# Two row maxima from one difference product, a smaller copy of the sums, and semaphores cleared in the next program

## The chip, the cores and the metric

The kernel runs on one core of one Trainium2 chip. The metric is device time in microseconds (us). The engines are TensorE (PE in the profile, with its weight loads as PEld), VectorE (DVE), ScalarE (ACT), GpSimd (POOL) and SyncE (SP, which here only issues DMAs). The kernel before takes 1731.61 us (median of three runs, 1728.04 to 1735.49).

## What is computed

The whole chain is: an attention block over x of shape (4, 1024, 128) with 16 heads of 8 dimensions, a residual and layer norm; then two layers of a local attention and a gated feed-forward block; then a second attention block with a Taylor softmax and a feed-forward block with integer weights. The change touches mainly the first block:

```python
q = split_heads(embedding @ Wq + bq)      # (4, 16, 1024, 8)
k = split_heads(embedding @ Wk + bk)
v = split_heads(embedding @ Wv + bv)
scores = jnp.einsum('bhqd,bhkd->bhqk', q, k) / np.sqrt(8)
attn = jax.nn.softmax(scores, axis=-1)    # over 1024 keys
av = jnp.einsum('bhqk,bhkd->bhqd', attn, v)
out = av.transpose(0, 2, 1, 3).reshape(b, s, e) @ Wo + bo
```

The softmax needs the maximum of every query's 1024 scores. The kernel forms that maximum from a product of its own, ahead of the scores that it exponentiates.

## The kernel before

The kernel is a row of programs in one launch, each between barriers of all engines: projection (`phase_l0_project`), heads (`phase_l0_heads`), the two local layers (`phase_layers`), the second attention (the mixer, `phase_l1_attention`), and the last feed-forward block (`phase_ffn`).

**The heads program.** Queries and keys are kept as three bf16 parts each, and six pairs of parts stacked on 48 partitions give a product of full precision. Batches 0 and 1 lie on partitions 0 to 63 ("group 0"), batches 2 and 3 on partitions 64 to 127 ("group 1"). The work is cut in 32 *units*: one head and one half of the queries (512), for all four batches. A unit has eight *steps* g (one block of 128 keys each), numbered 0 to 7, and a step has two *half-steps* k = 0 and 1. In half-step k TensorE issues, for the current unit, two score products of group k (`hd_pS`, L951), and between them two products for the maxima of a later unit (`hd_pX`, L935, called *cross products* here); then eight products with the values for an earlier step (`hd_pO`, L968). So the order of a half-step is score, cross, score, cross, values.

**The maxima.** A *row* of this stream is one batch and 128 queries, 16 rows a unit; its 1024 keys are two cross products of 512 keys. `ROW_ORDER` alternates the groups: an even row lies in group 1, an odd one in group 0. `score_and_cross` takes row + k in half-step k, so a cross product never stands in the group of the scores around it. A cross product fills one of three PSUM banks (`RING = 3`); VectorE takes its maximum over 512 keys (`hd_top`, L1101), 32 of them a unit, and the bank is free again. `bank()` makes TensorE wait until the maximum that used the bank last is done. After the 32nd, `fold` (L1106) reduces them to 16 and negates. GpSimd splits that in two bf16 terms, TensorE turns them (L942, once a unit, after step 5), ScalarE copies them (L1051) and SyncE stores them by four DMAs into the operand of the scores (L826). So the exponential (`hd_E`, L1069, two a step) needs no bias. The stream runs 22 rows ahead: a unit's steps 5, 6 and 7 carry rows 0 to 5 of the unit after next, its steps 0 to 4 rows 6 to 15 of the next one.

**Other work of a unit.** In step 1 ScalarE copies the sums of the unit before (`hd_O`, L1044), and TensorE waits for that before it starts new sums; after step 2 TensorE turns them (L978) into a bank of the ring, ScalarE copies that (`hd_OS`, L1057, 128x512) and GpSimd divides. SyncE loads the queries and keys of the head after next (L814, 12 DMAs each) between the two stores of the negated maxima.

**Semaphores.** Each program's semaphores are cleared behind it by `Scope.clear` (L94 to L96): a barrier of all engines, the clear on GpSimd, another barrier. Behind the local layers two such clears stand one after the other (heads, layers), behind the mixer one.

## Time and profile before

| | us |
|---|---|
| median of three runs | 1731.61 |
| the profiled execution, its own time | 1729.86 |
| its span, first to last instruction | 1728.1 |
| outside the span | 1.8 |

| stage | from and to, us |
|---|---|
| projection | 0 to 53 |
| heads, up to the first scores | 53 to 93 |
| heads, 32 units | 93 to 750 |
| tail of the heads, start of the layers | 750 to 782 |
| two local layers | 782 to 1479 |
| mixer | 1482 to 1646 |
| last feed-forward block | 1648 to 1728 |

Over the span TensorE is busy 91%, VectorE 81%, ScalarE 69%, GpSimd 46%. A matmul's recorded end is modelled, so TensorE's busy share says little; the distance between the starts of two matmuls says more. VectorE and ScalarE start an instruction before the last one has ended where nothing is waited for, so the mean duration is longer than the distance from one start to the next. TensorE's granted clock is 1.00 from 110 us to the end of the units.

### The profile page before, as it was taken

To read this page: it belongs to the slowest core of one execution; us is meant where nothing else is said; L and a number is where in the kernel's file an instruction comes from. 1 tells how busy PE (TensorE), PEld (TensorE's weight loads), DVE (VectorE), ACT (ScalarE), POOL (GpSimd) and SP (SyncE) were. 2 spreads that over 40 slices of the span, in tenths; PEclk is the share of its full clock that TensorE was granted. 3 is DMA by queue.
4 is the path that set the end of the run, shared out by engine and by line. 5 is a ranking of instruction groups with operands and counts; after the bars stand their busy time and mean duration, and the time that the engine had idled before them with its cause. 6 is when DMAs were issued, how large, how long until landed. Compare 5 with 4: busy or idle time off the path is not lost. (4 is left out here: it accounts for less than half of the span.)

```text
span 1728.1 us, 41224 instructions
## 1 busy us (share of the span) xinstructions
PE 1574.9 (91%) x14986; PEld 806.7 (47%) x14986; DVE 1393.2 (81%) x2949; ACT 1187.2 (69%) x2461; POOL 787.9 (46%) x605
## 2 busy tenths in 40 slices
PE   6499999999999999968999998999999989699887
PEld 4122223223223232244777775667777755344454
DVE  6799999999999999646999996689999968343355
ACT  5168888888888888865788784267888744555421
POOL 4211111112221114247888882288888825644301
PEclk9589999999999999988999999999999999999999
DMA  5203111000000000111223222322232222000001
GB/s 166 75 20 129 34 36 38 20 20 20 21 20 20 21 22 17 49 51 39 59 57 83 61 54 62 80 53 62 57 92 62 55 57 66 1 1 2 1 18 32
DMA packets 124384, 79.14 MB, mean 46 GB/s; under 512 B 50594, under 2 KB 110940, under 8 KB 123932
## 3 DMA queue, kind: packets, MB, share of 16 engines
q1 hardware_dynamic: 122796, 75.44, 16.4%
q8 instruction: 120, 1.97, 0.5%
q10 hardware_dynamic: 1392, 1.12, 0.2%
q14 instruction: 76, 0.62, 0.1%
HBM read 42.82 MB, written 16.79 MB: 34 GB/s over the span
## 5 line engine op out<-in xcount | busy, mean ns | idle before, releaser
L1101 DVE TENSOR_REDUCE hd_top<-hd_pX 128x1 f32<-128x512 f32 x1024 | 623.6, 680 | 32.8 <-PE hd_pX L935 32.8
L1069 ACT ACTIVATE hd_E<-hd_pS 128x1024 f32<-128x1024 f32 x512 | 524.7, 1025 | 82.1 <-PE hd_pS L951 59.9
L935 PE MATMUL hd_pX<-l_K,l_Q 48*128 48x512 bf16 x1024 | 342.3, 396 | 26.1 <-DMA l_Q<-q_parts 21.5
L968 PE MATMUL hd_pO<-hd_E,l_V 128*32 128x256 f32 x4096 | 327.6, 392 | 18.0 <-ACT hd_O L1044 18.0
L951 PE MATMUL hd_pS<-l_Q,l_K 50*128 50x512 bf16 x1024 | 310.5, 384 | 3.0 <-DMA l_Q<-hd_negp 2.0
L883 POOL TENSOR_TENSOR hd_inv<-hd_OS,hd_minus 128x16 f32<-128x16 f32 x31 | 90.0, 2902 | 443.4 <-ACT hd_OS L1057 430.8
L1815 POOL TENSOR_TENSOR w_inv<-w_ss,w_mhalf 128x16 f32<-128x16 f32 x64 | 186.4, 2913 | 0.0
L1710 ACT ACTIVATE w_pS<-w_pS,w_nb 128x128 f32<-128x128 f32 x512 | 178.5, 365 | 6.5 <-DVE w_nb L1901 4.7
L1804 POOL TENSOR_TENSOR w_C<-w_C,w_N 128x1024 f32<-128x1024 f32 x64 | 151.0, 2360 | 61.3 <-DVE w_N L1875 61.0
L968 PEld LDWEIGHTS hd_pO<-hd_E,l_V 128*32 128x32 f32 x4096 | 81.7, 108 | 171.3 <-issue 124.7
L951 PEld LDWEIGHTS hd_pS<-l_Q,l_K 50*128 50x128 bf16 x1024 | 59.0, 94 | 197.8 <-issue 184.7
L1717 ACT COPY w_ET<-w_pS 128x512 f32<-128x512 f32 x128 | 75.3, 590 | 97.9 <-PE w_pS L1545 97.3
L935 PEld LDWEIGHTS hd_pX<-l_K,l_Q 48*128 48x128 bf16 x1024 | 87.6, 93 | 106.8 <-DVE hd_top L1101 69.9
L1502 PE MATMUL w_pQK<-early_wqkv,early_rows 128*128 128x512 f32 x256 | 124.4, 609 | 11.6 <-PEq L800 6.4
L1810 POOL TENSOR_TENSOR w_C<-w_C,w_inv 128x1024 f32<-128x1024 f32 x64 | 121.8, 1903 | 5.0
L1710 ACT ACTIVATION_READ_ACCUMULATOR w_pS<-w_pS,w_nb 128x1 f32 x512 | 118.1, 231 | 0.0
L1872 DVE TENSOR_TENSOR w_C<-w_pQK,early_tab 128x512 f32<-128x512 f32 x128 | 87.2, 681 | 21.4 <-ACT w_SQ L1688 20.8
L1875 DVE TENSOR_TENSOR w_N<-w_pQK,early_tab 128x256 f32<-128x256 f32 x256 | 95.2, 413 | 0.0
L1910 DVE TENSOR_TENSOR w_E<-w_pS,w_rec 128x512 f32<-128x512 f32 x128 | 88.4, 691 | 4.4
L1560 PEld LDWEIGHTS w_pO<-w_ET,w_VA 128*64 128x64 f32 x1024 | 58.6, 137 | 58.7 <-issue 56.4
L1901 DVE TENSOR_REDUCE w_nb<-w_pS 128x8 f32<-128x1024 f32 x64 | 78.1, 1221 | 9.6 <-PE w_pS L1537 4.6
L1567 PEld LDWEIGHTS w_pO<-early_lwo,w_OT 128*128 128x128 f32 x512 | 66.6, 191 | 34.1 <-ACT w_OT L1703 20.2
(290 smaller groups left out, 2785.0 us busy)
## 6 DMA issues: line engine op xcount, KB each, us to landing
w_VA<-w_V SPq DMA_DIRECT2D x127, 128.0 KB, 2.3
l_Q<-q_parts SPq DMA_DIRECT2D x192, 32.0 KB
l_K<-k_parts SPq DMA_DIRECT2D x168, 32.0 KB
m<-early_rows SPq DMA_DIRECT2D x64, 64.0 KB, 1.7
f_H<-m SPq DMA_DIRECT2D x32, 128.0 KB, 2.7
f_X<-m SPq DMA_DIRECT2D x16, 256.0 KB, 3.0
q_parts<-pj_ptq SPq DMA_DIRECT2D x8, 384.0 KB, 2.5
k_parts<-pj_ptk SPq DMA_DIRECT2D x8, 384.0 KB, 2.5
```

Of the source, the lines that this page charges most:

```text
L883: nc.gpsimd.tensor_tensor(inv[:, :, :], sums[:, :, :, HD], power, ALU.pow).then_inc(inverted, 1)
L935: nc.tensor.matmul(px[:, :], Q[m.j][rows, m.z, b, t * P:(t + 1) * P], K[m.j][rows, b, k * 512:(k + 1) * 512], start=True, stop=True).then_ ...
L951: last = nc.tensor.matmul(pS[k][:, b, :], K[n.j][rows, b, g * P:(g + 1) * P], Q[n.j][rows, n.z, b, :], start=True, stop=True)
L968: last = nc.tensor.matmul(pO[VW * b:VW * b + VW, cols], V[n.j][:, b * NT + g, :], E[g % SLOTS][:, b, cols], start=(g == 0 and half == 0), ...
L1069: nc.scalar.activation(E[g % SLOTS][:, 2 * k:2 * k + 2, :], pS[k][:, :, :], ACT.Exp).then_inc(exped[k], 1)
L1101: nc.vector.tensor_reduce(top2[m.z][:, ROW_ORDER[q], k:k + 1], pX[slot][:, :], AX.X, ALU.max).then_inc(topped, 1)
L1502: last = nc.tensor.matmul(pQK[:, z, :], HT[:, t.turn, :], t.wqkv[:, z * INNER:(z + 1) * INNER], start=True, stop=True)
L1710: last = nc.scalar.activation(pS[t.u][:, r, p, :], pS[t.u][:, r, p, :], ACT.Exp, bias=nb[:, t.u, i:i + 1], accum_out=tot[:, i:i + 1])
L1804: nc.gpsimd.tensor_tensor(C[:, t.u, :, :], C[:, t.u, :, :], N[:, t.u, :, :], ALU.add).then_inc(added, 1)
L1810: nc.gpsimd.tensor_tensor(c, c, over_heads(inv[:, :]), ALU.mult).then_inc(rotated, 1)
L1815: nc.gpsimd.tensor_tensor(inv[:, :], ss[:, :], mhalf[:, :], ALU.pow).then_inc(inv_ready, 1)
L1875: last = nc.vector.tensor_tensor(sin[:, :, mine], src[:, :, other], ts[:, :, mine].broadcast_to([P, WH, half_d]), ALU.mult)
```

## The change

1. **One pass for two maxima.** For two rows of each unit (rows 3 and 7 of its 16; 5 and 7 in the first unit) the two passes over the two halves of the keys become one. For a query q and keys a of the first half and b of the second, max(q.a, q.b) = q.b + relu(q.(a - b)). The key difference a - b of batch 0 is made once by GpSimd in the projection program, split in three bf16 parts and stored (`d_parts`); SyncE loads it for each head (six DMAs more, `load_d`). TensorE multiplies q with the difference instead of with the first half (`"lift"`), ScalarE writes its relu to SBUF (`lead`), and VectorE adds that to the second half's product and takes the maximum in one `tensor_tensor_reduce` (`"pair"`).
2. **The order within such a pair of rows.** The difference product is issued first, then the two products of the row before it, then the second half: (row + 1, first), (row, first), (row, second), (row + 1, second).
3. **The copy of the turned sums** takes 9 of each 32 columns (128x144 for 128x512).
4. **Clears.** The two clears behind the layers and the one behind the mixer are gone. GpSimd clears a program's semaphores within the next program, with no barrier. To make room, two pairs of semaphores of the layers (`inverted`, `scaled`) become one each with counts of both.

```diff
+    def release(self):
+
+        self.signals.pop_all()
+        self.nc.clear_and_free_semaphores(self.handles)
...
+                    if j + 1 == len(K):
+                        for half in range(2):
+                            pool.wait_ge(taken["k"][half], 1)
+                        nc.gpsimd.tensor_tensor(DF, F["k"][:, 0, :], F["k"][:, 1, :], ALU.subtract).then_inc(differed, T // CH // 2)
...
+                pool.wait_ge(differed, T // CH // 2)
+                su = Step(pool, d_step, 4, 0)
+                su.then_wait(nc.gpsimd.tensor_copy(DP[0], DF))
+                su.then_wait(nc.gpsimd.tensor_tensor(DR, DF, DP[0], ALU.subtract))
+                su.then_wait(nc.gpsimd.tensor_copy(DP[1], DR))
+                su.done(nc.gpsimd.tensor_tensor(DP[2], DR, DP[1], ALU.subtract))
+                su.end()
...
-        OS = s.sb("OS", [P, HQ])
+        OS = s.sb("OS", [P, QT, B, HW])
+        lead = kept.mixer_in["HT"]
+        pairs = kept.mixer_in["N"][:, 0].rearrange("p t d -> p (t d)")
...
+        def lifted_rows(m):
+
+            return (5, 7) if m.n == 0 else (3, 7)
+
+        def row_pair(m, row):
+
+            if row + 1 in lifted_rows(m):
+                return [(row + 1, 0, "lift"), (row, 0, "top"), (row, 1, "top"), (row + 1, 1, "pair")]
+            return [(row + r, k, "top") for r in range(2) for k in range(2)]
+
...
+            def load_d(eng, h, j, sem):
+
+                for band, parts in enumerate(PART_PAIRS):
+                    eng.dma_start(KD[j % 2][band * HD:band * HD + HD, :], d_parts[parts[1], bass.ds(h * HD, HD), :]).then_inc(sem, 16)
...
+                    load_d(sp, h, j, loaded[j])
...
+                def bank(kind, m=None):
+
+                    slot, held = banks.take(kind, m)
+                    if held is None:
+                        return pX[slot]
+                    what, last = held
+                    if what in ("top", "pair"):
+                        pe.wait_ge(topped, last)
+                    elif what == "lift":
+                        pe.wait_ge(lifted, last)
+                    elif what == "neg":
+                        pe.wait_ge(neg_split[last.z], last.h + 1)
+                    else:
+                        pe.wait_ge(o_taken, last.n + 1)
                     return pX[slot]
 
-                def cross(m, q, k):
+                def cross(m, q, k, kind):
 
                     r, i = divmod(ROW_ORDER[q], GB * QT)
                     b, t = divmod(i, QT)
                     rows = slice(GROUP_ROWS * r, GROUP_ROWS * r + BANDS)
                     if m.z == 0 and q == 0 and k == 0:
-                        pe.wait_ge(loaded[m.j], LOADS * (m.round + 1))
-                    px = bank("top", TOPS * m.n + 2 * q + k)
-                    nc.tensor.matmul(px[:, :], Q[m.j][rows, m.z, b, t * P:(t + 1) * P],
-                                     K[m.j][rows, b, k * 512:(k + 1) * 512], start=True, stop=True).then_inc(crossed, 1)
-
...
-                            cross(m, row + k, b)
+                            cross(m, *items[2 * k + b])
...
-                    nc.scalar.copy(OS[:, :], pX[slot][:, :]).then_inc(o_taken, 1)
...
+                    turned = pX[slot][:, :].rearrange("p (t b c) -> p t b c", t=QT, b=B)[:, :, :, 0:HW]
+                    nc.scalar.copy(OS[:, :, :, :], turned).then_inc(o_taken, 1)
...
+                def lift_rows(m, row):
+
+                    for q, k, kind in row_pair(m, row):
+                        slot, _ = banks.take(kind)
+                        if kind == "lift":
+                            act.wait_ge(crossed, banks.crosses)
+                            if banks.lifts > 2:
+                                act.wait_ge(topped, banks.paired[banks.lifts - 3])
+                            nc.scalar.activation(lead[:, banks.lifts % 2, :], pX[slot][:, :], ACT.Relu).then_inc(lifted, 1)
...
                 def unit(n, before, after, after2):
                     for g in range(NT):
+                        m, row = in_stream(g, after, after2)
+                        if m.exists():
+                            lift_rows(m, row)
                         act.wait_ge(summed[g % SLOTS], (NT // SLOTS) * n.n + g // SLOTS)
...
-                def top(m, q):
-                    if q == 0:
+                def top(m, q, k, kind):
+                    if q == 0 and k == 0:
                         dve.wait_ge(folded[m.z], m.h)
-                    for k in range(2):
-                        slot, _, _ = banks.take()
-                        dve.wait_ge(crossed, TOPS * m.n + 2 * q + k + 1)
-                        nc.vector.tensor_reduce(top2[m.z][:, ROW_ORDER[q], k:k + 1], pX[slot][:, :], AX.X, ALU.max).then_inc(topped, 1)
+                    slot, _ = banks.take(kind)
+                    if kind == "lift":
+                        return
+                    dve.wait_ge(crossed, banks.crosses)
+                    best = top2[m.z][:, ROW_ORDER[q], k:k + 1]
+                    if kind == "pair":
+                        dve.wait_ge(lifted, banks.lifts)
+                        nc.vector.tensor_tensor_reduce(pairs, pX[slot][:, :], lead[:, banks.lifts % 2, :], 1.0, LEAST, ALU.add, ALU.max, best)\
+                            .then_inc(topped, 1)
+                    else:
+                        nc.vector.tensor_reduce(best, pX[slot][:, :], AX.X, ALU.max).then_inc(topped, 1)
...
-    exped, inverted, scaled, e_turned, et_ready = (s.sems(n) for n in "exped inverted scaled e_turned et_ready".split())
+    exped, e_turned, et_ready = (s.sems(n) for n in "exped e_turned et_ready".split())
+    inverted, scaled = s.sem("inverted"), s.sem("scaled")
...
-                pe.wait_ge(scaled[r], t.k + 1)
+                pe.wait_ge(scaled, 2 * t.k + r + 1)
...
             feed.halves(pool)
+            ended.release()
...
+                    if n == 2:
+                        ended.release()
...
-            phase_layers(nc, room, layers, kept, start, landed, feed, pad, into_mixer)
-            heads.signals.close()
-            layers.signals.close()
+            phase_layers(nc, room, layers, kept, start, landed, feed, pad, into_mixer, heads)
...
-            mixer.signals.close()
```

**TensorE, first unit, step 6.** These rows stand in TensorE's queue around the unit's sixth step, before the change. `hd_pS` is a score product, `hd_pX` a cross product (`l_K` the keys, `l_Q` the queries), `hd_pO` the products with the values.

```order
L968 MATMUL hd_pO<-hd_E,l_V 32x256 x4
L951 MATMUL hd_pS<-l_Q,l_K 128x512
L935 MATMUL hd_pX<-l_K,l_Q 128x512
L951 MATMUL hd_pS<-l_Q,l_K 128x512
L935 MATMUL hd_pX<-l_K,l_Q 128x512
L968 MATMUL hd_pO<-hd_E,l_V 32x256 x4
```

And the same half-step after it (`l_D` is the key difference):

```order
L1030 MATMUL hd_pO<-hd_E,l_V 32x256 x4
L1013 MATMUL hd_pS<-l_Q,l_K 128x512
L999 MATMUL hd_pX<-l_D,l_Q 128x512
L1013 MATMUL hd_pS<-l_Q,l_K 128x512
L999 MATMUL hd_pX<-l_K,l_Q 128x512
L1030 MATMUL hd_pO<-hd_E,l_V 32x256 x4
```

The number of products is the same. What no name shows is the group: row + 1 is odd, so the difference product of half-step 0 lies on partitions 0 to 47, as the scores of half-step 0 do (0 to 49). In half-step 1 the first cross product is now the second half of the even row, in group 1, as that half-step's scores are. Before, all four lay in the other group than their scores; now two of the four do.

**VectorE, one unit.** Before, from one fold (`hd_neg`) to the next:

```order
L1106 TENSOR_REDUCE hd_neg<-hd_top_0 128x16
L1101 TENSOR_REDUCE hd_top_1<-hd_pX 128x1 x32
L1106 TENSOR_REDUCE hd_neg<-hd_top_1 128x16
```

After (`ISA` is the pair pass in its two instructions; `kept_HT` holds the relu, `kept_N` takes the unused sums):

```order
L1180 TENSOR_REDUCE hd_top_0<-hd_pX 128x1 x6
L1177 ISA kept_N,hd_top_0<-hd_pX,kept_HT 128x512
L1177 ISA hd_top_0 128x1
L1180 TENSOR_REDUCE hd_top_0<-hd_pX 128x1 x6
```

Thirty-two maxima become 6, a pair pass, 6, a pair pass and 16. A pair pass is an instruction over 128x512 with two inputs and one that writes 128x1.

**ScalarE, from the copy of the turned sums on.** After the change:

```order
L1120 COPY hd_OS<-hd_pX 128x144
L1140 ACTIVATE hd_E<-hd_pS 128x1024 x6
L1113 CAST hd_negp<-hd_pX 32x128
L1130 ACTIVATE kept_HT<-hd_pX 128x512
L1140 ACTIVATE hd_E<-hd_pS 128x1024 x4
L1130 ACTIVATE kept_HT<-hd_pX 128x512
```

The two L1130 rows are new: a relu ahead of the exponentials of step 6 and one ahead of those of step 0.

## Rows read from the trace of the kernel before

**Rows 1.** Busy time by window, the steady part of the heads program.

```profile
core 0: us, PE busy (x) PEld busy (x) DVE busy (x) ACT busy (x) POOL busy (x), PEclk, DMA share, GB/s
176.00:720.00 544.00, 525.91 (x5271) 162.80 (x5268) 523.52 (x883) 471.02 (x509) 121.64 (x160) 1.00 0.08 23
```

**Rows 2.** Timeline of VectorE, one unit from fold to fold.

```profile
415.06 0.19 DVE L1106 TENSOR_REDUCE hd_neg<-hd_top 128x16 f32<-128x32 f32 x1
415.16 3.67 DVE L1101 TENSOR_REDUCE hd_top<-hd_pX 128x1 f32<-128x512 f32 x6
419.01 8.46 DVE L1101 TENSOR_REDUCE hd_top<-hd_pX 128x1 f32<-128x512 f32 x14 [0.18 <-PE hd_pX L935]
427.69 2.48 DVE L1101 TENSOR_REDUCE hd_top<-hd_pX 128x1 f32<-128x512 f32 x4 [0.22 <-PE hd_pX L935]
430.49 4.87 DVE L1101 TENSOR_REDUCE hd_top<-hd_pX 128x1 f32<-128x512 f32 x8 [0.32 <-PE hd_pX L935]
435.40 0.19 DVE L1106 TENSOR_REDUCE hd_neg<-hd_top 128x16 f32<-128x32 f32 x1
```

**Rows 3.** Timeline of TensorE: steps 6, 7, 0 and 1 begin at 417.00, 419.69, 421.90, 424.23.

```profile
417.00 0.39 PE L951 MATMUL hd_pS<-l_Q,l_K 50*128 50x512 bf16 x1
...
417.23 0.38 PE L951 MATMUL hd_pS<-l_Q,l_K 50*128 50x512 bf16 x1
417.69 0.39 PE L935 MATMUL hd_pX<-l_K,l_Q 48*128 48x512 bf16 x1
...
418.58 0.39 PE L951 MATMUL hd_pS<-l_Q,l_K 50*128 50x512 bf16 x1
...
419.69 0.39 PE L951 MATMUL hd_pS<-l_Q,l_K 50*128 50x512 bf16 x1
...
421.90 0.39 PE L951 MATMUL hd_pS<-l_Q,l_K 50*128 50x512 bf16 x1
421.90 0.39 PE L935 MATMUL hd_pX<-l_K,l_Q 48*128 48x512 bf16 x1
422.12 0.38 PE L951 MATMUL hd_pS<-l_Q,l_K 50*128 50x512 bf16 x1
...
424.23 0.39 PE L951 MATMUL hd_pS<-l_Q,l_K 50*128 50x512 bf16 x1
...
426.68 0.64 PE L968 MATMUL hd_pO<-hd_E,l_V 128*32 128x256 f32 x8 [0.56 <-ACT hd_O L1044]
```

**Rows 4.** Timeline of TensorE in the last unit, which has no cross products.

```profile
741.19 0.60 PE L951 MATMUL hd_pS<-l_Q,l_K 50*128 50x512 bf16 x2
...
742.29 0.60 PE L951 MATMUL hd_pS<-l_Q,l_K 50*128 50x512 bf16 x2
```

**Rows 5.** Groups of instructions: busy us, mean ns of one, idle before.

```profile
L1101 DVE TENSOR_REDUCE hd_top<-hd_pX 128x1 f32<-128x512 f32 x1024 | 623.6, 680 | 32.8 <-PE hd_pX L935 32.8
L1710 ACT ACTIVATION_READ_ACCUMULATOR w_pS<-w_pS,w_nb 128x1 f32 x512 | 118.1, 231 | 0.0
L1872 DVE TENSOR_TENSOR w_C<-w_pQK,early_tab 128x512 f32<-128x512 f32 x128 | 87.2, 681 | 21.4 <-ACT w_SQ L1688 20.8
L1901 DVE TENSOR_REDUCE w_nb<-w_pS 128x8 f32<-128x1024 f32 x64 | 78.1, 1221 | 9.6 <-PE w_pS L1537 4.6
L1908 DVE RECIPROCAL w_rec<-w_tot 128x4 f32<-128x4 f32 x128 | 21.4, 167 | 4.1 <-ACT w_pS L1710 4.1
L1044 ACT COPY hd_O<-hd_pO 128x512 f32<-128x512 f32 x32 | 18.5, 580 | 0.9 <-PE hd_pO L968 0.9
```

**Rows 6.** Timeline of SyncE's DMA issues in the same unit.

```profile
410.11 4.76 SPq L814 DMA_DIRECT2D l_K<-k_parts  x12
417.39 23.03 SPq L826 DMA_DIRECT2D l_Q<-hd_negp  x8
```

**Rows 7.** Block-end barriers (L1387, L2437) by line: durations, start.

```profile
L1387 PEldq EVENT_SEMAPHORE  x1: 51/51/51, 1478.9 to 1478.9; - x1
...
L2437 PEldq EVENT_SEMAPHORE  x1: 51/51/51, 1646.3 to 1646.3; - x1
```

**Rows 8.** Timeline: first work behind the clears, mixer and last block.

```profile
1481.59 2.05 PE L2504 MATMUL la_pM<-kept_HT,kept_wqkv 128*128 128x512 f32 x2 [8.77 <-PEq L96]
...
1647.50 0.10 POOL L2156 MEMSET f_halves<- 128x4 f32 x1 [3.62 <-POOLq L96]
```

More of the change, by code:

```diff
@@ L479, in _ @@
                         store(i - 1, j)
+                sp.wait_ge(d_step, 4)
+                for part in range(3):
+                    sp.dma_start(d_parts[part], DP[part]).then_inc(d_stored, 16)
                 for j in range(2):
                     store(TURNS - 1, j)
+                sp.wait_ge(d_stored, 16 * 3)
                 for j in range(2):
@@ L843, in head @@
                         kept.load(sp, a, h)
-                for h in range(2):
-                    load(sp, h, h, Q, q_parts, 0)
+                load(sp, 0, 0, Q, q_parts, 0)
+                load_d(sp, 0, 0, first_d)
+                load(sp, 1, 1, Q, q_parts, 0)
+                load_d(sp, 1, 1, loaded[1])
                 store_neg(0, 0, 0)
@@ L979, in close @@
                     last.then_inc(o_turned, 1)
-                    turned[1] = n
                 for m, rows in ((Unit(0), ROWS), (Unit(1), AHEAD - ROWS)):
-                    for q in range(rows):
-                        for k in range(2):
-                            cross(m, q, k)
-                        if m.n == 0 and q >= ROWS - 8 and q % 2:
-                            n = (q - ROWS + 8) // 2
+                    for row in range(0, rows, 2):
+                        for item in row_pair(m, row):
+                            cross(m, *item)
+                        if m.n == 0 and row >= ROWS - 8:
+                            n = (row - ROWS + 8) // 2
                             kept.turn_rows(pe, n // 2, n % 2, pS[n // 2][:, n % 2, :])
@@ L1019, in _ @@
                 pT = tail.banks(banks.at % RING)
-                pe.wait_ge(topped, TOPS * UNITS)
+                pe.wait_ge(topped, banks.tops)
+                pe.wait_ge(lifted, banks.lifts)
                 pe.wait_ge(o_taken, UNITS - 1)
@@ L1049, in take_neg @@
                         act.wait_ge(neg_stored[m.z], NEGS * m.h)
-                    slot, _, _ = banks.take("neg")
+                    slot, _ = banks.take("neg", m)
                     nc.scalar.copy(negp[m.z][:, :], pX[slot][0:MAX_ROWS * ROWS, 0:P]).then_inc(neg_split[m.z], 1)
@@ L1119, in unit @@
                         if m.exists():
-                            for q in range(row, row + 2):
-                                top(m, q)
+                            for item in row_pair(m, row):
+                                top(m, *item)
                         if g == FOLD_AT and after.exists():
@@ L1124, in unit @@
                         if g == TURN_AT and after.exists():
-                            banks.take("neg")
+                            banks.take("neg", after)
                         if g == CLOSE_AT and not n.is_first():
-                            banks.take("out")
+                            banks.take("out", before)
                 units(unit)
@@ L2489, in _ @@
                     step(b)
+                ended.release()
             @block.tensor
@@ L2771, in build @@
             start = LocalStart(nc, layers, kept, pad["xa"])
-            phase_l0_heads(nc, heads, kept, a, q_parts, k_parts, v_all, attn, operands, tokens["xa"], landed, start)
+            phase_l0_heads(nc, heads, kept, a, q_parts, k_parts, d_parts, v_all, attn, operands, tokens["xa"], landed, start)
         with ExitStack() as rooms:
```

134 lines of the change are left out of this document (75 added, 59 removed).

## The prediction, made before the changed kernel ran

> **What bounds the kernel now.** I read the busy time by window first: in 544 us of the heads program VectorE is busy 523.52, TensorE 525.91, ScalarE 471.02 [rows 1]. The units are 38% of the span, and the change lies in them, so the loop decides. Its period is the distance between two folds, 435.40 - 415.06 = 20.34 us a unit [rows 2]. Fourteen maxima take 8.46 us with the last one's 0.68 [rows 2, 5], so a maximum takes (8.46 - 0.68) / 13 = 0.598 where it waits for nothing. Thirty-two of them and 0.10 for the fold are 19.24. The other 1.10 are three waits for TensorE (0.18, 0.22, 0.32 [rows 2]), the tails that no next maximum overlaps, and smaller rests.
>
> Then TensorE. A half-step that waits for nothing is 419.69 - 418.58 = 1.11 us [rows 3]; in the last unit, without cross products, it is (742.29 - 741.19) = 1.10 [rows 4]. So cross products cost TensorE nothing today. The reason stands in the starts: score 421.90, cross 421.90, next score 422.12 [rows 3]. A score and a cross product of the other partition half start together, and the next score 0.22 later. Two scores of the same half, with nothing between them, start 0.22 apart as well (0.60 for both less 0.38 for one [rows 3, 4]). Products on the same partitions queue; those on different halves don't.
>
> TensorE's own unit is 16 x 1.11, and it also turns the sums, turns the negated maxima and waits 0.56 for ScalarE's copy of the sums [rows 3], which brings it over 19 too. Neither engine has the unit alone: each is late at its own places, and only three banks lie between them. What counts is where TensorE waits for a bank. In step 6 a cross product starts at 417.69, 0.46 after the score ahead of it: VectorE is behind. Step 7 takes 421.90 - 419.69 = 2.21, no wait. Step 0 takes 424.23 - 421.90 = 2.33, a wait of 0.11 [rows 3]. In steps 1 and 2 it is VectorE that waits, 0.22 and 0.32.
>
> **VectorE's part.** Two maxima of a lifted step become one pair pass: an instruction over 128x512 with two inputs, and one that writes 128x1. The trace has no such pass. Its nearest rows: a two-input operation from PSUM and SBUF over 512 columns, 0.68 (L1872), and the shortest small operation shown here in numbers, 0.17 (L1908) [rows 5]: I take 0.85. Below, the second one costs nothing: 0.68. Above, the pass runs at half speed, like a pass over 1024 columns, 1.22 (L1901), and its read takes ScalarE's 0.23 (L1710): 1.45. A lifted step is then 2 x 0.598 + 0.85 = 2.05 for VectorE instead of 2.39, 0.34 less, 0.69 a unit, 21 us over 31 units.
>
> I count that gain at almost nothing. Steps 6 and 0 are the lifted ones. After step 6 TensorE doesn't wait in step 7, and after step 0 VectorE is the one that waits in steps 1 and 2: what it saves there makes these waits longer. The maxima that TensorE waits for, those of steps 3 to 5 and the first half of 6, start from an empty queue after the wait in step 2, before and after the change. What can be had is the 0.11 of step 0.
>
> [...]
>
> **TensorE's part.** The number of products stays, but in a lifted step two of four cross products stand in the half of their scores. Half-step 0: score, difference product on the same partitions 0.22 later, score 0.22 after that, and the next cross product beside it. The half-step grows from 1.11 to 1.33. Half-step 1: the first cross product is queued behind its score in the same way, again 0.22. Now by step.
>
> - Step 0: two half-steps of 1.33 are 2.66, against 2.33 now: +0.33.
> - Step 6: the first half-step already waits 0.46 for a bank, which covers its 0.22; the second doesn't: +0.22.
> - Step 7: VectorE gets step 6's second half-step 0.22 late and its pair pass is 0.25 longer than a maximum, so it is 0.47 later than today while TensorE is 0.22 later. TensorE led by two maxima less some 0.1 there; the last cross product of step 7 waits: +0.17.
>
> That is 0.72 a unit: 31 x 0.33 for step 0 and 30 x 0.39 for steps 6 and 7 are 21.9 us, in round numbers +22.
>
> [...]
>
> **What lies beside other work.** ScalarE gets two passes over 128x512 a unit, 0.58 each as its copy (L1044 [rows 5]), and the copy of the turned sums shrinks to 144 columns. It is idle 13% of the time, 2.7 us a unit [rows 1]; a relu delays an exponential by up to 0.6 less what ScalarE is ahead, and the scores that wait for that exponential come a whole step, 2.2 us, later. I take 0; if that cover is gone, it is at most 1.16 a unit. SyncE issues six DMAs more a head. Twelve of the keys' took 4.76, so six take 2.4 and end at 410.11 + 4.76 + 2.38 = 417.25, just ahead of the store of the maxima that is queued behind them, at 417.39 [rows 6]. The store has been followed by the scores that wait for it, and a longer unit gives it more room: 0. GpSimd's five operations and the three stores in the projection program lie beside work that VectorE bounds: 0. In the start of the heads program, where one maximum follows the other, two pairs save 2 x 0.34; six more DMAs stand ahead of the second head's queries, which nothing waits for yet: -0.5, between -1 and +2. The merged semaphores of the layers wait for the same events: 0.
>
> **Clears.** From the release of the layers' barrier at 1478.9 to the first product of the mixer at 1481.59 are 2.7 us, behind the mixer 1647.50 - 1646.3 = 1.2 [rows 7, 8]. All engines stand still in that. A tenth remains each time between a release and the first instruction: -3.7. The clears themselves now stand in GpSimd's queue where it has nothing due.
>
> **Sum.** +21.9 - 0.5 - 3.7 = +17.7 us. The profiled execution took 1729.86, which makes 1747.6; the median of the runs is 1.75 higher, so 1749.
>
> **Rivals.**
>
> - *The products of one half don't cost TensorE anything* (the array runs them together, or TensorE had that time). For it: TensorE's ends are modelled, and it idles in places. Against: the 0.22 between two scores. Then the unit loses only waits: 0.11 in step 0 and about as much in step 6, 31 x 0.2 = 6, with 4.2 from the rest: 1721. It decides from where the lifted steps lengthen a unit by less than 4.2 / 31 = 0.14 us; below that the kernel is faster. If all of VectorE's 21 us counted, 1706.
> - *The pair pass is dear.* For it: two instructions, the second of which needs the first one's end. Each 0.1 that it is longer makes the wait in step 7 as much longer, 30 x 0.1 = 3 us. At 1.25 that is +12: 1761; at 1.45 +18: 1767.
> - *ScalarE becomes the wait.* The relu stands in front of the exponentials of step 0, and the copy that TensorE awaits in step 1 comes after them. If half a relu arrives there, 0.3 x 31 = 9: 1759. Against: step 0 is longer for TensorE too.
> - *It nearly cancels*: the two half-steps cost half of what I count, because the waits for banks move into them: +11 - 4: 1739.
>
> **Chances.** My forecast 0.62; the products cost nothing 0.12; a dear pair pass 0.12; ScalarE 0.05; nearly cancelled 0.09. A measurement of this kernel can tell about 0.5%, 8.7 us, from no change. Faster by more than that is the first rival, 0.12; within 0.5% the last one, 0.09; slower the other three, 0.79. The forecast's own range, with the pass between 0.68 and 1.1, is 1744 to 1757. For eight in ten I go from 1728 to 1766.
>
> **What would show it.** In the changed profile the period from fold to fold should be 21.05. In steps 6 and 0 the second score of a half-step should start 0.44 after the first; if it starts 0.22 after it, the first rival holds. VectorE's idle time before the maxima should grow from 33 to more than 60 us, its busy time fall. The two passes' durations are there to read. The first product of the mixer should follow the barrier within 0.2. Wrong it would be above all if the period is below 20.34.

## The result, and the profile after

The changed kernel takes 1744.01 us (median of four runs, 1742.76 to 1747.22), the kernel before 1732.89 in the same series. The ratio is 1.008, 95% interval 1.0052 to 1.0108: slower, by 0.8%. The profiled execution took 1743.27, 13.4 more than that of before; the prediction had +17.7.

The first table cuts both traces at the same events.

| stretch (start of first work to start of next), us | before | after | difference |
|---|---|---|---|
| projection, up to the first load of the heads | 53.16 | 58.17 | +5.01 |
| to the first cross product | 10.46 | 10.84 | +0.38 |
| to the first score | 29.73 | 28.56 | -1.17 |
| first score to last score, 32 units | 651.37 | 666.51 | +15.14 |
| to the layers' first product | 33.39 | 33.76 | +0.37 |
| layers, to the mixer's first product | 703.48 | 699.89 | -3.59 |
| mixer, to the last block's first product | 166.10 | 163.19 | -2.91 |
| last block | 80.37 | 80.55 | +0.17 |

**The units.** First the busy time by window of the changed kernel, with the columns of [rows 1]: VectorE is busy 36 us less in the same 544, ScalarE 5 more, TensorE the same.

```profile
176.00:720.00 544.00, 524.56 (x5134) 162.92 (x5126) 487.35 (x861) 475.98 (x547) 116.45 (x157) 1.00 0.09 24
```

```profile
L1180 DVE TENSOR_REDUCE hd_top<-hd_pX 128x1 f32<-128x512 f32 x896 | 561.7, 684 | 75.5 <-PE hd_pX L999 72.5
...
L1177 DVE CUSTOM_DVE_ANT_0 kept_N<-hd_pX,kept_HT 128x512 f32<-128x512 f32 x64 | 43.6, 681 | 0.0
...
L1130 ACT ACTIVATE kept_HT<-hd_pX 128x512 f32<-128x512 f32 x64 | 38.2, 598 | 26.1 <-PE hd_pX L999 15.0 <-DVE hd_top L1180 8.7
```

Now VectorE's timeline from fold to fold (start, us, line, operation, waits in brackets), which answers to [rows 2].

```profile
405.71 0.19 DVE L1185 TENSOR_REDUCE hd_neg<-hd_top 128x16 f32<-128x32 f32 x1
405.82 2.47 DVE L1180 TENSOR_REDUCE hd_top<-hd_pX 128x1 f32<-128x512 f32 x4
408.77 0.69 DVE L1180 TENSOR_REDUCE hd_top<-hd_pX 128x1 f32<-128x512 f32 x1 [0.48 <-PE hd_pX L999]
409.88 0.69 DVE L1180 TENSOR_REDUCE hd_top<-hd_pX 128x1 f32<-128x512 f32 x1 [0.41 <-PE hd_pX L999]
410.49 0.68 DVE L1177 CUSTOM_DVE_ANT_0 kept_N<-hd_pX,kept_HT 128x512 f32<-128x512 f32 x1
411.09 0.08 DVE L1177 DVE_READ_ACCUMULATOR2_ANT hd_top<- 128x1 f32 x1
411.09 3.27 DVE L1180 TENSOR_REDUCE hd_top<-hd_pX 128x1 f32<-128x512 f32 x5
414.74 0.69 DVE L1180 TENSOR_REDUCE hd_top<-hd_pX 128x1 f32<-128x512 f32 x1 [0.38 <-PE hd_pX L999]
...
426.59 0.19 DVE L1185 TENSOR_REDUCE hd_neg<-hd_top 128x16 f32<-128x32 f32 x1
```

The period is 20.88, not 20.34. The next pass starts 0.60 after a pair pass (410.49, 411.09), as after a maximum; the read of 0.08 starts with it. What VectorE saves comes back as waits for TensorE's products, in the brackets.

TensorE's timeline of step 0 shows why:

```profile
412.77 0.39 PE L1013 MATMUL hd_pS<-l_Q,l_K 50*128 50x512 bf16 x1
413.00 0.38 PE L999 MATMUL hd_pX<-l_D,l_Q 48*128 48x512 bf16 x1
413.03 0.39 PE L999 MATMUL hd_pX<-l_K,l_Q 48*128 48x512 bf16 x1
413.22 0.38 PE L1013 MATMUL hd_pS<-l_Q,l_K 50*128 50x512 bf16 x1
...
414.10 0.39 PE L1013 MATMUL hd_pS<-l_Q,l_K 50*128 50x512 bf16 x1
...
414.54 0.38 PE L1013 MATMUL hd_pS<-l_Q,l_K 50*128 50x512 bf16 x1
...
415.42 0.39 PE L1013 MATMUL hd_pS<-l_Q,l_K 50*128 50x512 bf16 x1
```

The difference product starts 0.23 behind the score of its half, the next score 0.22 behind that: the two scores are 0.45 and 0.44 apart, where they were 0.22 [rows 3], and the half-steps 1.33 and 1.32.

The six DMAs end just in time (SyncE's timeline): the store of the maxima follows at 428.92, 0.25 after them and 0.28 after the start of the copy it waits for.

```profile
420.73 5.38 SPq L868 DMA_DIRECT2D l_K<-k_parts  x12
426.29 2.38 SPq L853 DMA_DIRECT2D l_D<-d_parts  x6
428.92 1.42 SPq L880 DMA_DIRECT2D l_Q<-hd_negp  x2
```

**The projection.** VectorE's timeline, a piece of it, and GpSimd's beside it:

```profile
17.64 0.90 DVE L556 TENSOR_TENSOR pj_R<-pj_fq,pj_ptq 128x512 f32<-128x512 f32 x1
18.57 4.08 DVE L557 CAST pj_ptq<-pj_R 128x512 bf16<-128x512 f32 x1
22.68 0.69 DVE L558 TENSOR_TENSOR pj_ptq<-pj_R,pj_ptq 128x512 bf16<-128x512 f32 x1
23.40 0.98 DVE L556 TENSOR_TENSOR pj_R<-pj_fk,pj_ptk 128x512 f32<-128x512 f32 x1
24.41 1.26 DVE L557 CAST pj_ptk<-pj_R 128x512 bf16<-128x512 f32 x1
```

```profile
16.21 1.77 POOL L574 TENSOR_TENSOR kept_cast<-pj_fk 128x512 f32<-128x512 f32 x1 [2.27 <-ACT pj_ptk L542]
17.93 1.80 POOL L575 MEMSET l_K<- 128x2048 bf16 x1
19.67 1.80 POOL L576 MEMSET l_Q<- 128x2048 bf16 x1
21.42 0.94 POOL L577 MEMSET l_V<- 128x1024 f32 x1
...
23.92 1.47 POOL L584 TENSOR_TENSOR kept_cast<-kept_cast,l_D 128x512 f32<-128x512 f32 x1
```

GpSimd waits for its subtraction (L574), and that pushes the three clears behind it from 13.9 to 17.9 us. VectorE's conversion to bf16 starts under the first and ends 0.3 after the last: 4.08 us. The same conversion of before, and the first one of before, which began under one clear of GpSimd (to 13.05) and ended 0.28 after the next (to 13.94):

```profile
12.75 1.47 DVE L542 CAST pj_ptq<-pj_R 128x512 bf16<-128x512 f32 x1
...
18.47 0.69 DVE L542 CAST pj_ptq<-pj_R 128x512 bf16<-128x512 f32 x1
```

VectorE bounds this program: its last operation there ends at 49.98 before and at 54.99 after, 5.01 later, and the first load follows 3.18 behind it in both.

**The clears.** Release of the barrier behind the layers (by line), and the first product behind it (timeline): 0.1 apart, where [rows 7, 8] had 2.7. Behind the mixer, the release and the first work: less than 0.1 apart, where they were 1.2.

```profile
L1471 ACTq EVENT_SEMAPHORE  x1: 17/17/17, 1497.6 to 1497.6; - x1
```

```profile
1497.73 1.19 PE L2592 MATMUL la_pM<-kept_HT,kept_wqkv 128*128 128x512 f32 x1 [5.92 <-PEq L1471]
```

```profile
L2524 ACTq EVENT_SEMAPHORE  x1: 17/17/17, 1660.7 to 1660.7; - x1
```

```profile
1660.73 0.10 POOL L2241 MEMSET f_halves<- 128x4 f32 x1 [2.47 <-POOLq L2524]
```

From the last work ahead of such a barrier to TensorE's first product behind it are 2.92 and 1.62 us before, 0.31 and 0.47 in the changed kernel: 3.76 less.

### The profile page after: what moved, and what is told of

The parts are those of the page before. It is cut to its first block and busy times, and to the rows that moved or that the text cites. A ratio compares the mean times of both kernels' runs of the same rounds, so it can differ in the third digit from the quotient of the medians.

```text
span 1741.5 us, 41536 instructions
## 1 busy us (share of the span) xinstructions
PE 1587.0 (91%) x14986; PEld 811.8 (47%) x14986; DVE 1369.1 (79%) x2951; ACT 1209.3 (69%) x2525; POOL 793.1 (46%) x610
## 5 line engine op out<-in xcount | busy, mean ns | idle before, releaser
L1180 DVE TENSOR_REDUCE hd_top<-hd_pX 128x1 f32<-128x512 f32 x896 | 561.7, 684 | 75.5 <-PE hd_pX L999 72.5
L999 PE MATMUL hd_pX<-l_K,l_Q 48*128 48x512 bf16 x960 | 311.2, 394 | 24.0 <-DMA l_Q<-q_parts 21.9
L1013 PE MATMUL hd_pS<-l_Q,l_K 50*128 50x512 bf16 x1024 | 329.7, 384 | 1.8 <-ACT hd_E L1140 1.4
L1013 PEld LDWEIGHTS hd_pS<-l_Q,l_K 50*128 50x128 bf16 x1024 | 66.1, 94 | 209.5 <-issue 183.0
L999 PEld LDWEIGHTS hd_pX<-l_K,l_Q 48*128 48x128 bf16 x960 | 78.0, 93 | 80.4 <-DVE hd_top L1180 43.6
```

Source lines behind the costliest of these rows:

```text
L999: nc.tensor.matmul(px[:, :], Q[m.j][rows, m.z, b, t * P:(t + 1) * P], keys, start=True, stop=True).then_inc(crossed, 1)
L1013: last = nc.tensor.matmul(pS[k][:, b, :], K[n.j][rows, b, g * P:(g + 1) * P], Q[n.j][rows, n.z, b, :], start=True, stop=True)
L1180: nc.vector.tensor_reduce(best, pX[slot][:, :], AX.X, ALU.max).then_inc(topped, 1)
```

## Experiments

All times below are us. The period is the median distance of two folds; the steps are medians over 30 units, from the starts of their scores.

| kernel | step 0 | 1 | 2 | 3 | 4 | 5 | 6 | 7 | period |
|---|---|---|---|---|---|---|---|---|---|
| before | 2.33 | 3.03 | 2.80 | 2.21 | 2.24 | 2.82 | 2.68 | 2.21 | 20.34 |
| changed | 2.65 | 3.03 | 2.80 | 2.21 | 2.24 | 2.83 | 2.90 | 2.21 | 20.88 |
| e2, no lift | 2.34 | 3.03 | 2.80 | 2.21 | 2.25 | 2.83 | 2.69 | 2.21 | 20.35 |
| e3, order alone | 2.65 | 3.03 | 2.80 | 2.21 | 2.25 | 2.83 | 2.90 | 2.21 | 20.88 |
| e5, other half | 2.39 | 3.02 | 2.80 | 2.21 | 2.25 | 2.83 | 2.69 | 2.31 | 20.50 |
| e6, a step ahead | 2.26 | 3.03 | 2.80 | 2.21 | 2.25 | 2.83 | 2.57 | 2.21 | 20.16 |
| e8, four rows | 3.09 | 3.02 | 2.80 | 2.21 | 2.25 | 2.83 | 3.06 | 2.21 | 21.48 |
| e9, rows 11, 15 | 2.34 | 3.03 | 2.80 | 2.21 | 2.21 | 2.69 | 2.68 | 2.21 | 20.18 |
| e11, rows 9, 15 | 2.33 | 3.03 | 2.80 | 2.21 | 2.21 | 2.69 | 2.62 | 2.21 | 20.11 |

**e1: the clears alone.** The kernel before with the `release` calls and the merged semaphores of the diff, at the diff's places:

```
-            heads.signals.close()
-            layers.signals.close()
...
+            ended.release()
```

> The kernel before with the late clears alone (and the merged semaphores of the layers); heads and projection unchanged. Theory: the barriers go, 2.6 us behind the layers and 1.1 behind the mixer, -3.7 us, 1726 for a profiled execution against 1729.9. In the changed kernel the layers came out 3.6 and the mixer 2.9 us shorter, 6.5 in all; if the 2.8 beyond 3.7 belong to the clears too, 1723.4 here. Rival: the clears on GpSimd delay its own work in the next program and give part back: between 0 and -2.

Measured: 1727.64 (10 runs) against 1730.27, ratio 0.9981, interval 0.9963 to 1.0000, so -3.3 us by the ratio. The -3.7 and the rival's 0 to -2 both lie in that interval; only the -6.5 lies at its edge. The trace decides between them: from the last work ahead of the two barriers to the first product behind them the idle stretches are 0.31 and 0.47, as in the changed kernel, 3.76 less than before, and they are that in all twelve experiments to 0.01. In the same trace layers and mixer as a whole are 1.95 and 0.90 shorter, 0.9 less than the clears alone give. The other 2.8 us that the changed kernel had there don't come with the clears: over the twelve experiments the layers take 699.2 to 701.9 and the mixer 163.2 to 166.5, with the clears late in all of them. Much of the mixer's spread goes with TensorE's granted clock: 0.96 where it took 163.2 (the changed kernel and e11), 0.93 where it took 165.2 (e1, e4), 0.95 before (166.1, of which the clears are 1.2); e12, with 166.5 at 0.94, doesn't fit. For the layers, at 0.98 in every trace, the cause of 2.7 us of spread stays open.

**e2: nothing lifted.**

```
-            return (5, 7) if m.n == 0 else (3, 7)
+            return ()
```

> The changed kernel with no row lifted: 32 plain maxima a unit in the order of before, no difference products, no relus, no pair passes. The loads of the key difference, the narrow copy of the sums, the projection's extra work and the late clears stay. Theory (the order of the products makes the unit longer): the period of a unit is 20.34 again, 0.54 less, -16.5 us over the units, +1.2 in the start of the heads: about 1728. Rival 1 (the six DMAs more a head, or what stands behind them, make the unit longer): the period stays near 20.88, 1744. Both leave the projection at 58.3.

Measured: period 20.35, units 652.60 us, 1732.45, ratio 1.0007 (0.9989 to 1.0025). The projection stayed long (58.20). So loads, narrow copy and late clears are not what makes a unit longer. The total is 4 above the expected 1728, since layers and mixer were 3.4 longer than in the changed kernel.

**e3: the order of the changed kernel, with plain products.** As e2, and in the lifted steps:

```
+            if row + 1 in ((5, 7) if m.n == 0 else (3, 7)):
+                return [(row + 1, 0, "top"), (row, 0, "top"), (row, 1, "top"), (row + 1, 1, "top")]
```

> As the kernel without lifted rows, but in the two steps that were lifted the four plain cross products stand in the changed kernel's order, so that two of the four stand in the partition half of their scores. Nothing is saved on VectorE, ScalarE has no relu. Theory (products of one half queue, 0.22 each, 0.32 in step 0 and 0.21 in step 6): the period is at least 20.34 + 0.53 = 20.87, up to 21.1 if VectorE, which now has all 32 maxima, is late in step 7; 1744 to 1751. Rival (the relus before the exponentials or the pair passes make the unit longer, not the order): 20.34, as without lifted rows, 1728.

Measured: period 20.88, every step as in the changed kernel, 1747.69, ratio 1.0092 (1.0072 to 1.0112). VectorE's timeline, with all 32 maxima:

```profile
406.36 0.19 DVE L1187 TENSOR_REDUCE hd_neg<-hd_top 128x16 f32<-128x32 f32 x1
406.46 3.77 DVE L1182 TENSOR_REDUCE hd_top<-hd_pX 128x1 f32<-128x512 f32 x6
...
427.26 0.19 DVE L1187 TENSOR_REDUCE hd_neg<-hd_top 128x16 f32<-128x32 f32 x1
```

This settles two things. The order of the products alone costs the 0.54 us of a unit, without a relu, a pair pass or a difference. And in that order lifting itself, two passes less for VectorE and two relus more for ScalarE, changes no step: what it saves is worth nothing.

**e4: GpSimd's clears of the fourth buffers on VectorE.**

```
             def _(dve):
+                Q, K, V, _ = operands
+                nc.vector.memset(K[-1][:, :, :], 1.0)
+                nc.vector.memset(Q[-1][:, :, :, :], 0.0)
+                nc.vector.memset(V[-1][:, :, :], 0.0).then_inc(cleared, 1)
                 dve.wait_ge(weights_in, 16 * 7)
```

GpSimd clears three buffers instead of four, and its subtraction stands behind those clears.

> The changed kernel with the clearing of the fourth buffers of keys, queries and values moved from GpSimd to VectorE, which does it at the start of the projection while it waits for its first input; GpSimd then has nothing left to clear when it subtracts. Theory (GpSimd's clears of 17.9 to 22.9 us held up VectorE's conversion, 4.08 instead of 0.43 to 0.69): no conversion over 1.5 us, the first load of the values starts at 54 to 55.5 instead of 58.35, -3 to -4 us, 1740. Rival (ScalarE's wait for the subtraction, or the three stores, made the projection longer): it stays at 58 or grows, since the subtraction comes no earlier: 1743.

Measured: the first load starts at 55.64, 2.53 earlier. The longest conversion is 1.26. In the trace the clears take VectorE from 1.2 to 5.2 us, where it idles. The total, 1744.83, ratio 1.0076 (1.0057 to 1.0095), doesn't tell 2.5 us from none; the traces do: with GpSimd's clears where the changed kernel has them the first load came at 57.28 to 58.89 in five of them (the changed kernel, e2, e3, e5, e6), without them at 55.45 to 55.73 in three (e4, e7, e8). The 2.48 us that stay lie beside GpSimd's five operations (17.1 to 23.3): VectorE's two-input operations take up to 1.53 there instead of 0.69, its conversions up to 1.26 instead of 0.43, and from 25.04 on every operation takes its old time again.

```profile
17.64 1.28 DVE L560 TENSOR_TENSOR pj_R<-pj_fq,pj_ptq 128x512 f32<-128x512 f32 x1
18.95 0.72 DVE L561 CAST pj_ptq<-pj_R 128x512 bf16<-128x512 f32 x1
19.70 1.53 DVE L562 TENSOR_TENSOR pj_ptq<-pj_R,pj_ptq 128x512 bf16<-128x512 f32 x1
```

**e5: the lifted row in the other half-step.** The relu moves between the two exponentials.

```
-                return [(row + 1, 0, "lift"), (row, 0, "top"), (row, 1, "top"), (row + 1, 1, "pair")]
+                return [(row, 0, "top"), (row, 1, "top"), (row + 1, 0, "lift"), (row + 1, 1, "pair")]
```

> The changed kernel with the same two lifted rows, but in a lifted step the even row's two products stand in the first half-step and the lifted row's two (the difference first) in the second, so that no cross product stands in the half of its scores. The relu comes between the two exponentials of its step. Theory (the order costs TensorE 0.53 a unit, the pair pass itself takes the time of one maximum): the period falls from 20.88 to 20.34 or below, 20.0 if the time saved on VectorE counts in steps 6 and 0; 1727 to 1718. Rival (the relu now comes behind an exponential of 1.06 us and its product is made only 0.25 before the one that it is added to, so VectorE waits for it): the wait of some 1 us takes the gain back, 20.5 to 20.9, 1732 to 1744.

Measured: period 20.50, 1734.21, ratio 1.0027 (1.0016 to 1.0038). Both held in part: the order's price is gone (both scores of a half-step are 0.23 apart again), and VectorE waits 0.64 for each relu (waits of VectorE: us in total, times, longest), which eats the saved pass:

```profile
DVE kept_N L1177 <- ACT kept_HT L1130: 31.6, 49, 0.9
```

**e6: the difference product one step ahead.** For two neighbouring odd rows a and a + 2, the first step of the two issues both rows' first items, the second both rows' second ones. The relu stands behind both exponentials of its step:

```
+                kinds = [(("lift", "pair") if q in up else ("top", "top"))[late] for q in (a, a + 2)]
+                return [(row, 0, "top"), (row, 1, "top"), (a, late, kinds[0]), (a + 2, late, kinds[1])]
```

> The changed kernel with the same two lifted rows, but the difference product is issued one step (two rows) ahead of the second half's product, as the last of its step; no cross product stands in the half of its scores, and the relu has about a step to be done. Theory: nothing is late any more, the period is 20.34 less the 0.46 and 0.11 that TensorE waited for banks in steps 6 and 0 of the kernel before: 19.8, 31 x (20.88 - 19.8) = 33 us less than 1744, 1711. Rival 1 (TensorE gets no more than the waits of one step, since VectorE's saving lies where it waits anyway): 20.1 to 20.3, 1720 to 1726. Rival 2 (ScalarE, with two relus a unit ahead of exponentials that TensorE waits for, becomes the wait): 20.34 or more, 1728 or more.

Measured: period 20.16, 1729.07, ratio 0.9996 (0.9982 to 1.0009). My 19.8 fell, rival 1 came nearest, with its period but not with its time (1720 to 1726): steps 6 and 0 lose 0.11 and 0.07 of the 0.46 and 0.11 that TensorE waited for banks. The trace of e6 shows what holds step 6 now:

```profile
398.23 0.59 ACT L1139 ACTIVATE kept_HT<-hd_pX 128x512 f32<-128x512 f32 x1
...
398.53 0.38 PE L1015 MATMUL hd_pS<-l_Q,l_K 50*128 50x512 bf16 x1
...
398.88 0.39 PE L1001 MATMUL hd_pX<-l_K,l_Q 48*128 48x512 bf16 x1
```

The relu ends at 398.82 and frees the bank in which the cross product starts at 398.88: ScalarE has taken VectorE's place. Between 200 and 700 us TensorE's waits for a bank that VectorE holds fell from 41.0 us to 18.0, and 9.2 for the relus are new. The shorter units also wait for the stores of the negated maxima, which stand behind the six new DMAs (waits of the score weights between 200 and 700 us; before it was 1.4):

```profile
PEld hd_pS L1015 <- DMA l_Q<-hd_negp: 14.9, 25, 1.9
```

**e7: e6 with the four lines of e4** (GpSimd clears three buffers instead of four in both).

> The kernel with difference products one step ahead, and with the clearing of the fourth buffers moved to VectorE's idle start. Theory (the two don't touch each other): 2.9 us less than with the step ahead alone, and the same period; 1708 if the period is 19.8, 1720 if it is 20.2. Rival: the projection's gain is lost again in the start of the heads, no difference between the two.

Measured: 1725.83 (12 runs), ratio 0.9976 (0.9964 to 0.9988), period 20.16, first load at 55.45 instead of 57.28, 1.8 earlier where 2.9 were expected. The two add up, but neither of the expected totals (1708, 1720) came.

**e8: e7 with four rows lifted** (two relus one after the other).

```
-            return (5, 7) if m.n == 0 else (3, 7)
+            return (5, 7) if m.n == 0 else (1, 3, 5, 7)
```

> As the one before, with four rows of each unit lifted instead of two (rows 1, 3, 5, 7; two in the first unit): 28 passes a unit for VectorE, four relus for ScalarE, still 32 cross products. Theory that VectorE's time counts (0.60 for each pass saved): 0.3 to 1.2 less a unit than with two, down to 19.2 to 19.5, 1690 to 1700. Rival (ScalarE: 17.7 us busy a unit in the kernel before, plus 4 x 0.58 is 20.0, which leaves nothing for its waits): the period rises to 20.3 or more, over 1725. Rival 2 (TensorE alone bounds it from two on): the same period as with two.

Measured: period 21.48, 1762.00, ratio 1.0173 (1.0152 to 1.0193). ScalarE, as the rival had it, and more than it said. Steps 0 and 6, behind the double relus, take 3.09 and 3.06: TensorE waits for the banks that they hold.

```profile
PEld hd_pX L1004 <- ACT kept_HT L1142: 43.5, 71, 1.0
```

**e9: rows 11 and 15 instead of 3 and 7**, else as e7. They belong to batch 1, and so does the key difference, which GpSimd takes one turn later.

```
-            return (5, 7) if m.n == 0 else (3, 7)
+            return (11, 15) if m.n == 0 else (11, 15)
...
-                    pool.wait_ge(taken["k"][half], 1)
+                    pool.wait_ge(taken["k"][half], 2)
```

> As the kernel with the difference products a step ahead and the clearing on VectorE, but the key difference is that of batch 1, and the lifted rows are 11 and 15 of every unit instead of 3 and 7: the pair passes come in steps 2 and 4, just ahead of the fold, the relus at the end of steps 1 and 3. Theory (a saving counts only where TensorE waits for VectorE next, and that is the first half of step 6, behind the maxima of steps 3 to 5 that start from an empty queue; with rows 3 and 7 the wait of 0.46 there only became one of 0.35 for the relu, which ended 0.055 before the product): the half-step falls from 1.46 to 1.11, step 0 to 2.22, period 19.75 to 19.85, 31 x 0.35 = 11 us less than 1726, 1715. Rival 1 (the negated maxima, turned and copied there, hold the bank as long): 20.1, 1725. Rival 2 (the relu at the end of step 3 delays an exponential that TensorE waits for, or the subtraction, one turn later, makes the projection longer): 20.3 or more, over 1730.

Measured: 1722.98 (10 runs), ratio 0.9957, interval 0.9942 to 0.9971. Period 20.18. The place of the gain was not the one expected: step 6 stays 2.68, steps 4 and 5 lose 0.03 and 0.13. VectorE's timeline shows why:

```profile
392.57 1.89 DVE L1193 TENSOR_REDUCE hd_top<-hd_pX 128x1 f32<-128x512 f32 x3 [0.33 <-PE hd_pX L1005]
394.37 0.68 DVE L1190 CUSTOM_DVE_ANT_0 kept_N<-hd_pX,kept_HT 128x512 f32<-128x512 f32 x1
...
395.10 0.19 DVE L1198 TENSOR_REDUCE hd_neg<-hd_top 128x16 f32<-128x32 f32 x1
395.20 2.48 DVE L1193 TENSOR_REDUCE hd_top<-hd_pX 128x1 f32<-128x512 f32 x4
```

Step 4 still has four passes, the pair one of them. The pass that is saved is the one that the difference product would have had, in step 3, and there VectorE runs out of products (0.33). From step 4 on, eight passes and the fold, 8 x 0.60 + 0.10 = 4.9, stand against TensorE's 2 x 2.21 = 4.42, and the difference comes back as TensorE's waits for banks: in this trace a cross product of step 5 starts 0.26 behind its score (395.94, 395.68), one of step 6 0.46 (397.73, 397.27), as before the change.

**e10: row 15 alone.**

```
-            return (11, 15) if m.n == 0 else (11, 15)
+            return (15,) if m.n == 0 else (15,)
```

> As the one before, with row 15 alone lifted: one relu at the end of step 3, one pair pass in step 4. Theory: the pair pass nearest to the fold is the one that counts (VectorE waits in step 2 anyway, so what row 11 saves there is lost): the same period as with two, 19.8. Rival (each saved pass counts, 0.60 at most): half of what two bring.

Measured: the period is 20.18, not 19.8, and no step differs from e9's by more than 0.01; 1725.25, ratio 0.9962 (0.9947 to 0.9977). Row 11's pass is worth nothing: not each saved pass counts.

**e11: rows 9 and 15, row 9's difference product in step 5.**

```
+                odd = (((1, 0, "top"), (9, 0, "lift")), ((3, 0, "top"), (1, 1, "top")), ((5, 0, "top"), (3, 1, "top")),
+                       ((7, 0, "top"), (5, 1, "top")), ((7, 1, "top"), (9, 1, "pair")))[row // 2]
```

> As the kernel with rows 11 and 15 of batch 1 lifted, but with row 9 instead of 11, and its difference product moved five steps ahead, to the end of step 5; the odd rows' products between move half a step each, so that steps 5 and 3 have three passes for VectorE and all others four. (In the first unit row 9 is lifted in its own block.) The traces show that the pass is saved where the difference product stands, not where the pair pass stands: row 15's product in step 3 took 0.16 off steps 4 and 5, row 3's in step 5 and row 7's in step 7 took 0.12 and 0.07 off steps 6 and 0, row 11's in step 1 nothing. Theory: the two add up, period 20.34 - 0.16 - 0.12 to 0.18 = 20.0 to 20.06, 31 x 0.15 = 4.6 us less than 1723, 1718. Rival (the wait in step 6 is set by the relu and the copy of the negated maxima whatever VectorE does, and a gain in one place returns in the next): 20.18, 1723.

Measured: period 20.11 where 20.0 to 20.06 were expected, 1724.84, ratio 0.9968 (0.9954 to 0.9982), not told apart from e9. Half of the further gain came (0.07 in step 6); the units of this run also wait 14.1 us for the stores, as e6's.

**e12: late clears and e4's edit on the kernel before, nothing lifted.**

> The kernel before with the late clears and with the clearing of the fourth buffers on VectorE, nothing else: no lifting, no key difference. It tells what lifting is worth at its best place. Theory: the clears' 2.5 to 3.7 and about 1 from the projection (the one conversion of 1.47 that stood beside GpSimd's clearing), period 20.34: 1726. Rival (lifting is worth nothing at any place): as good as the lifted kernels, 1718 to 1723.

Measured: 1729.16 (12 runs), ratio 0.9993 (0.9978 to 1.0008), period 20.34. The rival falls: e9's interval lies below this one. So does the 1726: the first load came 0.36 earlier, not 1, and the units were longer than before. They took 654.37 us, and e1's 655.11, at the period of before (651.37). The fourth period of a run is 0.0 to 4.8 us over its kernel's median (0.33 in the changed kernel, 1.49 before, 4.76 in e1), and this blurs all comparisons of 3 us. TensorE waits there for the store of the negated maxima, 0.3 us in the changed kernel, 1.5 before and 2.6 in e1 (to 159.89 us). In the four runs with more than 3 us there (e1, e10, e11, e12) TensorE's granted clock is 0.50 for 3.4 or 6.8 us, beginning between 158.9 and 160.3, in or just behind such a wait; in all others it stays at 1.00 through that unit, and the excess is at most 1.7.

## Why the prediction was right, and where not

**Direction and size.** The forecast held: slower, 1749 against 1744.01, just inside the forecast's own range of 1744 to 1757. That the number lies in this range is luck: the units were 6.8 us better than counted, layers and mixer together 2.8, and the projection 5.0 worse, and without that last error the kernel would have been at 1739. The signs that it named came: second scores 0.45 behind the first (0.44 said), 75.5 us of idle time before the maxima (more than 60), the mixer's first product 0.1 behind the barrier (within 0.2), and a period of 20.88 where 21.05 was said.

**TensorE, step 0 (+0.33) and step 6 (+0.22): right.** +0.32 and +0.22, the first half-step of step 6 covered by its wait of 0.46 as said (1.58 before and after). e3 shows that the order alone does this and e2 that without it nothing is left, so the first rival (products of one half cost nothing) is out.

**TensorE, step 7 (+0.17): wrong, the size of the pair pass.** The term rested on a pass 0.25 longer than a maximum. The pair pass takes 0.60 from start to start, as a maximum. The mistake was to set a mean duration (0.68, with the tail that the next pass overlaps) and a small operation's whole duration against a distance between starts; the read started at 411.09, with the first instruction recorded to 411.17. The 0.17 would need the 0.25; without it VectorE is 0.22 late like TensorE and step 7 stays 2.21. That is 5 of the 6.8 us; the rest lies in the first and fourth units, 0.6 and 1.2 less over their kernel's period than before.

**VectorE's saving counted at nothing: right in the changed order.** Period and steps are the same with 32 passes (e3) and with 30. It is not right for every order: with the same two rows lifted out of TensorE's way, 0.18 of a unit comes (e6), and with row 15 0.16 (e10).

**ScalarE at nothing: right, with little room.** In the changed kernel no step is longer for it. With the relu behind an exponential (e5) or two relus in a row (e8) it is the wait.

**SyncE at nothing: right at this period.** At 20.16 the stores behind the new DMAs are late (e6, e11).

**GpSimd and the stores in the projection at nothing: the step that failed.** They cost 5.01 us. "Beside work that VectorE bounds" was taken as cover, but GpSimd's work slowed VectorE itself, on the path. The trace of before had a sign of it that I didn't look at: its first conversion, at 12.75, took 1.47 beside the clears. Not every operation was slowed beside every other: VectorE's two-input operations took 0.69 beside clears (14.25 and 14.98 in the kernel before) and up to 1.53 beside GpSimd's arithmetic (19.70 in e4), its conversions 4.08 under three clears in the changed kernel and up to 1.26 beside the arithmetic (24.41 there). What holds a conversion under the clears isn't shown, and is open. In the kernel before a second one, which started at 15.71 beside the end of a clear, took 0.54, and the clears of 13.88 and 15.91 took 2.09 and 2.08 instead of 1.81; the 4.08 of the changed kernel ran past the ends of two clears and ended behind the third. e4 shows that the moved clears were 2.5 of the 5.0; what stays lies beside the five operations. That the three stores cost nothing follows: VectorE waits for nothing there.

**Start of the heads -0.5, clears -3.7: right.** -0.8 measured from first load to first score; the idle stretches at the two barriers 3.76 shorter, and e1's ratio gives -3.3. The further 2.8 us of layers and mixer in the changed kernel are not the clears': they don't come back in e1. About 1.8 of them are the mixer, at a granted clock of 0.96 where the kernel before had 0.95; what makes the layers vary by up to 2.7 from run to run stays open.

**A version that beats both:** e9, 0.9957 of the kernel before: the late clears, VectorE clearing the fourth buffers, and the difference product where it costs TensorE nothing and where VectorE is short.

## What to carry to other kernels

Before an order of matmuls is changed, see which of them start together: what runs beside its neighbour today may queue tomorrow, and the price can be read from two starts (0.22 here). Work moved off an engine is worth what the next wait for that engine is, in the very step from which the pass goes (0.18 of a unit in e6, 0.16 in e10); elsewhere it turns into idle time (row 11 in e9, both rows in the changed order). And "beside other work" is a cover only if the one doesn't slow the other: here GpSimd's clears and arithmetic made VectorE's operations on the path up to nine times as long (4.08 for 0.43).

## What the runs showed of the hardware

- Two matmuls of 512 columns on the same partition half start 0.22 to 0.23 apart at a granted clock of 1.00 (412.77, 413.00, 413.22); a score and a cross product on different halves start together (415.42, 415.42), two cross products 0.03 apart (413.00, 413.03).
- A two-input pass with its maximum accumulated (PSUM and SBUF, 128x512) costs VectorE 0.60 from start to start (410.49, 411.09), no more than a maximum of one input (0.598 [rows 2]); its read of 0.08 starts with the next pass.
- A conversion of 128x512 from f32 to bf16, 0.43 alone, took 4.08 under three back-to-back clears of GpSimd (18.57 to 22.65; clears from 17.93 to 22.36). In the kernel before one took 1.47 beside two of them (12.75 to 14.22).
- The bank that a relu held was written again 0.06 after the relu's recorded end (398.82, 398.88): in step 6, with three banks and two engines that empty them, TensorE's wait moved from the one to the other and shrank only from 0.46 to 0.35.
- In the fourth unit TensorE waited 1.5 to 2.6 us for a store in four traces (e1, e10, e11, e12) and had a granted clock of 0.50 for 3.4 or 6.8 us from then on; the unit was 3.0 to 4.8 us over the median. In e6, e7 and e9 it waited 1.7, kept 1.00, and the unit was 1.6 to 1.7 over.
